# Splitting the feed-forward weights during attention, a two-step product for the last head group, and added filler matmuls in a one-launch decoder layer

### What does this kernel compute?

```python
def layernorm(x): return (x - mean(x)) / sqrt(var(x) + 1e-5)      # over the last axis

# 1. differential attention: 16 query heads on 4 key/value groups, head size 2 x 16, T = 256
q1, q2, k1, k2, v = project(layernorm(x)), rotary on q and k, causal mask
diff = softmax(q1 @ k1.T * s) - lam * softmax(q2 @ k2.T * s)      # s = 16 ** -0.5
out  = diff @ v
out  = groupnorm(out) * gn_w + gn_b      # mean and variance over (tokens, head columns), per head
x    = x + 0.8 * out @ Wo

# 2. each token goes to one of 4 experts by token id; W[e] = ctx_2048[e] is gate, up and down
h = layernorm(x);  x = x + (silu(h @ W[e].T) * (h @ W[e].T)) @ W[e].T

# 3. 8 experts (inner 176), the best 2 of a router, and a shared expert (inner 352, with biases)
h = layernorm(x)
w = top-2 softmax weights of h @ router_w.T
x = x + sum_e w[e] * (silu(h @ gate_w[e]) * (h @ up_w[e])) @ down_w[e] + shared(h)
```

### What was edited?

- The fp32 tiles `sgu`, `gu`, `dn` share their memory with the lo tiles, so the subtraction works in place. `gu_hi` takes the memory of the tiles of the projections (`x_in`, `xt`, `wqkv`, `table`, `rope`, `qk`), which are dead once attention proper runs; `sgu_hi` has its own. Only `dn_hi` and the new `ct_copy` still overlap attention's tiles.
- ScalarE makes hi pieces 0 to 9 inside the loop over head groups, one ahead of it and three in each of groups 1 to 3, ahead of the second exponential block; GpSimd makes lo pieces 0 to 8 there and piece 9 after the group norm. The three `dn` pieces stay in block 2 and behind it. VectorE makes no lo piece any more.
- The row sums of `ct` go from VectorE to ScalarE (copy with accumulation, after the last exponentials). `inv` moves into the PSUM bank of the sums, so the next group's sums wait for `a_inv`.
- `outputs` works in two steps: the products with the first 128 keys wait only for the first four exponential blocks, those with the other 128 for the last two. For the last group it stands ahead of the first group-norm product.
- Fillers: 2 ahead of `outputs(3)`, 10 ahead of the first variance product, 2 ahead of the second mean product, and the residual's product `x_own` moves behind that one; two places with 0 fillers go.

```diff
@@ -78,10 +78,12 @@
         wo = sb("wo", [P, NG, D + 1])
         ct = sb("ct", [P, ND, E1, D + 1])
-        row_sum = sb("row_sum", [P, 1 + NG + ND * E1])
-        sgu = sb("sgu", [P, ND, SI + E2 + SI])
-        gu = sb("gu", [P, E2, ND, 2 * INNER])
-        dn = sb("dn", [P, NCH, D])
+        row_sum = sb("row_sum", [P, 1 + NG])
+        shapes = ("sgu", [P, ND, SI + E2 + SI]), ("gu", [P, E2, ND, 2 * INNER]), ("dn", [P, NCH, D])
+        with ExitStack() as raw:
+            sgu, gu, dn = (raw.enter_context(nc.sbuf_tensor(name, shape, F32)) for name, shape in shapes)
+        sgu_lo, gu_lo, dn_lo = (sb(name + "_lo", shape, F32R) for name, shape in shapes)
+        sgu_hi = sb("sgu_hi", shapes[0][1], F32R)
         bias_in, bias = sb("bias_in", [3, 2, 2 * SI]), sb("bias", [1, D])
         const = sb("const", [P, NCONST])
...
@@ -133,30 +134,34 @@
         passed = sb("passed", [P, 64])
+        with ExitStack() as lead_in:
+            def sb_l(name, shape, dt=F32):
+                return lead_in.enter_context(nc.sbuf_tensor(name, shape, dt))
+            x_in, xt, wqkv = sb_l("x_in", [P, NT, D]), sb_l("xt", [P, ND, T]), sb_l("wqkv", [P, ND, QC + 2 * KC])
+            table, rope, qk = sb_l("table", [P, 2, NT, KC]), sb_l("rope", [P, 2, NT, QC + KC]), sb_l("qk", [P, NT, QC + KC])
+        gu_hi = sb("gu_hi", shapes[1][1], F32R)
         with ExitStack() as attention:
             def sb_a(name, shape, dt=F32):
                 return attention.enter_context(nc.sbuf_tensor(name, shape, dt))
+            sums_t, inv_t = sb_a("sums_t", [P, 2 * T]), sb_a("inv_t", [P, 2 * T])
+            parts_n = sb_a("parts_n", [P, 2, T])
             qt, kt = sb_a("qt", [P, H, T], F32R), sb_a("kt", [P, 2, KV, T], F32R)
             stack_q = sb_a("stack_q", [P, NT, H, 2, 4, DH], F32R)
             stack_k = sb_a("stack_k", [P, NT, KV, 2, 4, DH], F32R)
-            x_in, xt, wqkv = sb_a("x_in", [P, NT, D]), sb_a("xt", [P, ND, T]), sb_a("wqkv", [P, ND, QC + 2 * KC])
-            table = sb_a("table", [P, 2, NT, KC])
-            rope, qk = sb_a("rope", [P, 2, NT, QC + KC]), sb_a("qk", [P, NT, QC + KC])
             probs_0, probs_1 = sb_a("probs_0", [P, 2, REP, 2, T]), sb_a("probs_1", [P, 2, REP, 2, P])
-            sums_t, inv_t = sb_a("sums_t", [P, 2 * T]), sb_a("inv_t", [P, 2 * T])
-            parts_n = sb_a("parts_n", [P, 2, T])
             v = sb_a("v", [P, NT, KC])
         n_whole = HGROUPS[NSPLIT][1]
-        w_shape = ("gu", [P, E2, ND, 2 * INNER]), ("sgu", [P, ND, SI + E2 + SI]), ("dn", [P, NCH - n_whole, D])
-        (gu_hi, sgu_hi, dn_hi), (gu_lo, sgu_lo, dn_lo) = (
-            [sb(name + k, shape, F32R) for name, shape in w_shape] for k in ("_hi", "_lo"))
+        dn_hi = sb("dn_hi", [P, NCH - n_whole, D], F32R)
+        ct_copy = sb("ct_copy", [P, ND, E1, D])
         gate_t, gate_a, hid = sb("gate_t", [P, HID]), sb("gate_a", [P, HID]), sb("hid", [P, HID])
         ht, ht_whole = sb("ht", [P, 2, NCH - n_whole, P], F32R), sb("ht_whole", [P, n_whole, P])
...
         S_RING, B_RING, SUM_BANK, O_BANK = (0, 1, 2), (3, 4, 5), 6, 7
+        inv = bank[:, SUM_BANK, 0:2 * NU]
         XT_BANK, K_BANK, QA_BANK, QB_BANK, V_BANK, KT_BANK = (0, 1), 2, 3, (6, 7), 6, (1, 2)
         DEV_BANK, G_BANK, WO_BANK, WARM_BANK = (0, 4), (1, 3), 0, 2
@@ -279,14 +286,12 @@
                 return gu[:, e, :, :], gu_hi[:, e, :, :], gu_lo[:, e, :, :]
             c0, n = HGROUPS[i - W_DOWN]
             o = slice(at(i - W_DOWN), at(i - W_DOWN) + n)
-            return dn[:, c0:c0 + n, :], dn_hi[:, o, :], dn_lo[:, o, :]
+            return dn[:, c0:c0 + n, :], dn_hi[:, o, :], dn_lo[:, c0:c0 + n, :]
         def at(j):
             return sum(n for _, n in HGROUPS[:j])
-        DVE_PIECES = (2, 3, 8)
         def low_piece(engine, i):
             w, hi, lo = piece(i)
@@ -400,25 +405,32 @@
                                    const[:, C_PLUS_HALF:C_PLUS_HALF + 1].to_broadcast([P, E1 * P]), ALU.mult
                                    ).then_inc(t_routed, 1)
+            def low(i):
+                pool.wait_ge(w_hi, i + 1)
+                low_piece(pool, i).then_inc(w_lo, 1)
             shift(0, 0)
             shift(0, 1)
             for g in range(NG):
                 if g + 1 < NG:
                     shift(g + 1, 0)
+                for i in ((0,), (1, 2), (4, 5), (6, 7))[g]:
+                    low(i)
                 if g > 0:
                     attended(g - 1)
                 if g + 1 < NG:
                     shift(g + 1, 1)
                 if g > 0:
                     own_tokens(g - 1)
+                if g == 0:
+                    pool.wait_ge(b_bias_hi, 1)
+                    pool.tensor_tensor(bias_rows[:, :], bias_rows[:, :].bitcast(F32), bias_in[:, 1, :], ALU.subtract
+                                       ).then_inc(b_bias, 1)
                 if g == 1:
                     routes()
-            def low(i):
-                pool.wait_ge(w_hi, i + 1)
-                low_piece(pool, i).then_inc(w_lo_pool, 1)
-            low(0)
+                    low(3)
+            low(8)
             for k, gs in enumerate(HALVES):
...
@@ -426,7 +438,7 @@
                 pool.tensor_tensor(gtmp[:, 3, gs], gtmp[:, 2, gs], minus_half.to_broadcast([P, gs.stop - gs.start]),
                                    ALU.pow).then_inc(g_var, 1)
             pool.wait_ge(g_y_last, 1)
-            low(1)
+            low(9)
             for k in range(2):
@@ -450,13 +462,8 @@
                 if k == 1:
                     pool.wait_ge(pool_done, 2 * k + 2)
                     pool.tensor_scalar(quarter_sq[:, :], half_sq[:, 1:2], 0.5, None, ALU.mult).then_inc(pool_done, 1)
-                if k == 0:
-                    pool.wait_ge(b_bias_hi, 1)
-                    pool.tensor_tensor(bias_rows[:, :], bias_rows[:, :].bitcast(F32), bias_in[:, 1, :], ALU.subtract
-                                       ).then_inc(b_bias, 1)
-                for i in ((4, 5, 6), (7, 9, *range(W_DOWN, W_DOWN + NSPLIT)))[k]:
-                    low(i)
+                for j in ((0, 1), (2,))[k]:
+                    low(W_DOWN + j)
         @block.scalar
         def _(act):
@@ -533,19 +540,31 @@
             high(3)
             queries(1, query_use(1, 0))
             values()
+            act.wait_ge(s_sgu, 16)
+            high_piece(0)
             for g in range(NG):
                 shifted(g, 0)
                 exps(g, 0)
                 shifted(g, 1)
+                if g == 0:
+                    act.wait_ge(s_bias, 32)
+                    act.activation(bias_rows[:, :], bias_in[:, 0, :], ACT.Copy).then_inc(b_bias_hi, 1)
+                if g == 1:
+                    act.wait_ge(s_gu, 16 * (E2 // 2))
+                for i in (range(0), range(1, 4), range(4, 7), range(7, 10))[g]:
+                    high_piece(i)
                 exps(g, 1)
                 exps(g, 2)
                 if g + 2 < NG:
                     queries(g + 2, query_use(g + 2, 0))
-            act.wait_ge(s_sgu, 16)
-            act.wait_ge(s_gu, 16 * (E2 // 2))
-            act.wait_ge(s_dn, 32)
-            high_piece(0)
-            high_piece(1)
+            act.wait_ge(s_ctx, 16)
+            for c in range(ND):
+                for e in range(E1):
+                    ins = act.activation(ct_copy[:, c, e, :], ct[:, c, e, 0:D], ACT.Copy, scale=1.0 / D,
+                                         accum_out=ct[:, c, e, D:])
+                ins.then_inc(w_mean_ct, 1)
             act.wait_ge(a_ao_last, 1)
             act.activation(own_part[:, NG - 1, 0, :], ao[:, NG - 1, 0:P], ACT.Copy, scale=const[:, C_OWN0:C_OWN0 + 1]
@@ -563,13 +582,10 @@
                 act.wait_ge(b_xc, k + 1)
                 act.activation(xb[:, k, :], bank[:, b, 0:D + 1], ACT.Copy).then_inc(b_x, 1)
-            high_piece(2)
-            act.wait_ge(s_bias, 32)
-            act.activation(bias_rows[:, :], bias_in[:, 0, :], ACT.Copy).then_inc(b_bias_hi, 1)
+            act.wait_ge(s_dn, 32)
             residual(0, WO_BANK)
-            for i in range(3, 7):
-                high_piece(i)
+            high_piece(W_DOWN)
+            high_piece(W_DOWN + 1)
             act.wait_ge(pool_done, 2)
             for h in range(ND):
@@ -578,8 +594,7 @@
                 act.activation(z_tanh[:, cols], bank[:, Z_BANK[h], 0:P], ACT.Tanh, scale=half_b[:, 0:1])
                 act.activation(bank[:, Z_BANK[h], 0:P], bank[:, Z_BANK[h], 0:P], ACT.Square, scale=rstd_b[:, 0:1]
                                ).then_inc(b_act, 1)
-                for i in ((7,), range(8, W_DOWN + NSPLIT))[h]:
-                    high_piece(i)
+            high_piece(W_DOWN + 2)
             act.wait_ge(b_tr, 2)
             act.activation(xnt[:, 0, :, :], bank[:, XN_BANK, 0:D].rearrange("p (c t) -> p c t", c=ND), ACT.Copy
                            ).then_inc(b_xt, 1)
@@ -742,14 +757,14 @@
             def normalise(g):
                 dve.wait_ge(a_sum, g + 1)
```

(93 more changed lines are left out.)

### Where does the old version spend its time?

How to read it: one execution, slowest core, us unless ns; L and a number is a source line. 1 busy time by engine, 2 the same in 40 slices (tenths; PEclk the granted TensorE clock), 3 DMA queues, 4 the chain that set the end, 5 groups by cost and what they waited for, 6 DMA issues and landing times.

```text
span 104.1 us, 1608 instructions; the slowest of 8 cores (101.1 to 104.1 us)
## 1 busy us (share of the span) xinstructions
PE 91.6 (88%) x545; PEld 63.8 (61%) x545; DVE 70.2 (67%) x184; ACT 47.8 (46%) x91; POOL 44.9 (43%) x73
## 2 busy tenths in 40 slices
PE   4989998797999999988949829999987899999990
PEld 1278676684873585455414227849863677999970
DVE  3445899998996985791650676748889565576501
ACT  4010593657761666186092013739893213463410
POOL 5097034211101268035058003626996499991000
PEclk9999999999999999999995795579999859999999
DMA  2989999999980000000000000000000000000001
GB/s 42 207 217 267 312 329 289 343 342 323 338 258 20 0 0 6 0 0 0 0 3 6 0 0 0 3 0 0 0 0 0 6 0 0 3 0 0 0 0 50
DMA packets 5776, 8.76 MB, mean 84 GB/s; under 512 B 420, under 2 KB 4741, under 8 KB 5768
## 3 DMA queue, kind: packets, MB, share of 16 engines
q1 hardware_dynamic: 5768, 8.66, 27.8%
HBM read 8.52 MB, written 0.13 MB: 83 GB/s over the span
## 4 chain that ended last, share of the span: by engine, by line
PE 67%; DVE 18%; DMA 5%; issue 3%; ACT 3%; SPq 1%; POOL 1%; DVEq 0%
PE bank L1046 7%; PE bank L1110 6%; PE bank L1063 6%; PE bank L1281 5%; PE bank L1104 5%; PE bank L1282 5%; DMA wqkv<-dram_wqkv 5%; PE bank L1090 4%; PE bank L1220 4%; PE bank L1230 3%; DVE gu_lo L293 3%; PE bank L1102 3%; PE bank L1113 3%; PE bank L1087 3%; PE bank L1287 2%
## 5 line engine op out<-in xcount | busy, mean ns | idle before, releaser
L519 ACT ACTIVATE probs<-bank 128x512 f32<-128x512 f32 x24 | 13.5, 596 | 13.3 <-PE bank L1104 13.3
L739 DVE TENSOR_REDUCE nmax<-bank 128x2 f32<-128x512 f32 (+1 forms) x24 | 15.4, 681 | 1.2 <-PE bank L1090 1.2
L1104 PE MATMUL bank<-qt,kt 128*128 128x512 f32 x24 | 12.1, 535 | 0.5 <-ACT qt L508 0.5
L1090 PE MATMUL bank<-kt,qt 128*128 128x256 f32 (+1 forms) x32 | 11.6, 426 | 0.0
L1063 PEld LDWEIGHTS bank<-ident_r,stack_q 128*128 128x128 f32 x64 | 8.6, 191 | 2.2 <-DVE stack_q L714 1.6
L1063 PE MATMUL bank<-ident_r,stack_q 128*128 128x128 f32 x64 | 8.8, 271 | 1.0 <-DVE stack_q L714 1.0
L293 POOL TENSOR_TENSOR gu_lo<-gu,gu_hi 128x704 fp32r<-128x704 f32 x5 | 9.0, 1819 | 0.0
L745 DVE STREAM_TRANSPOSE sums_t<-bank 128x512 f32<-128x512 f32 x4 | 2.9, 717 | 8.0 <-PE bank L1113 8.0
L1046 PE MATMUL bank<-wqkv,xt 128*128 128x128 f32 (+1 forms) x32 | 8.1, 416 | 0.2 <-DMA wqkv<-dram_wqkv 0.2
L1028 PE MATMUL bank<-filler 128*128 128x512 bf16 x17 | 6.7, 517 | 1.4 <-DVE filler L646 1.4
L375 POOL TENSOR_SCALAR stack_q<-nmax 128x8 fp32r<-128x8 f32 x8 | 2.2, 278 | 12.8 <-DVE nmax L739 12.8
(11 more groups left out here) (184 smaller groups left out, 219.6 us busy)
## 6 DMA issues: line engine op xcount, KB each, us to landing
gu<-dram_gu SPq DMA_DIRECT2D x4, 704.0 KB, 12.8
dn<-dram_dn SPq DMA_DIRECT2D x1, 1664.0 KB, 18.5
ct<-dram_ctx SPq DMA_DIRECT2D x1, 1024.0 KB, 10.0
sgu<-dram_sgu SPq DMA_DIRECT2D x1, 712.0 KB, 9.0
wqkv<-dram_wqkv SPq DMA_DIRECT2D x1, 512.0 KB, 6.3
wo<-dram_wo SPq DMA_DIRECT2D x1, 512.0 KB, 7.0
x_in<-dram_x SPq DMA_DIRECT2D x1, 256.0 KB, 3.2
wqkv<-dram_wqkv SPq DMA_DIRECT2D x2, 128.0 KB, 5.6
```

Of the source, the lines that this page charges most:

```text
L519: act.activation(prob(g, s, t, l), ring_bank(k).rearrange("p (h s) -> p h s", h=REP), ACT.Exp, scale=DH ** -0.5).then_inc(a_taken, 1)
L739: dve.tensor_reduce(out, score_bank(g, i).rearrange("p (m s) -> p m s", m=n), AX_X, ALU.max, negate=True).then_inc(a_max, 1)
L1090: last = pe.matmul(o[:, j, :, :], qt[:, REP * g + h, t * P:(t + 1) * P], kt[:, :, g, 0:n], start=False, stop=True, skip_group_check=True)
L1104: pe.matmul(o, kt[:, l, g, s * P:(s + 1) * P], qt[:, REP * g:REP * (g + 1), t * P:(t + 1) * P], start=s != t, stop=True, skip_group_check= ...
```

### What were the times without the change?

| of the profiled execution | |
|---|---|
| span of the cores | 101.1 to 104.1 us; the profile is of core 1, with 104.1 us |
| granted TensorE clock, mean by core | 0.934 to 0.983 of full; core 1: 0.934 |
| busy share: PE, PE weight load | 88%, 61% |
| busy share: VectorE (DVE), ScalarE (ACT), GpSimd (POOL) | 67%, 46%, 43% |
| chain that ended last, by engine | PE 67%, DVE 18%, DMA 5%, issue 3%, ACT 3% |
| 24 exponentials of attention (L519) | 13.5 us busy, 13.3 us idle before them, all for products of L1104 |
| hi piece of 704 columns on ScalarE (L525) | 782 ns mean, 8 of them |
| lo piece of 704 columns on GpSimd (L293) | 1,819 ns mean, 5 of them |
| idle of GpSimd ahead of `shift` (L375), of `attended` (L382) | 12.8 us, 11.8 us |

### Faster or slower?

The kernel now needs 7.3% less time.

The changed kernel took 98.38 us (median of 4 runs, 97.73 to 108.69) against 106.38 us for the kernel before: 0.927 of it, with a 95% interval of 0.916 to 0.938, or 8.0 us less. Each ratio is against the kernel before on the same chip; medians are of all runs and, across chips, less exact (the kernel before took 105.69 and 107.46 us on the two chips of the experiments).

A forecast was written before the change was run, and what follows sets the result against it. From the last head group to block 2's end, a chain between TensorE, VectorE and small group-norm products binds; elsewhere TensorE is nearly full. Terms sum to 6.9 us, charges 0.5 and 0.3, slowest core gains about 6: 100.2 us, between 97.8 and 103.2.

The forecast's parts named there:

- The clock in the group norm: Eight `wo` products, 3.77 us at a low clock after idle 2.37 us; ten fillers in that gap would save 2 us.
- The charge of 0.3 us for fillers that outlast their wait: Cost set against the gains, 0.3 us, for filler matmuls on TensorE that run longer than the wait they fill.
- The last group's sums: Behind the last exponentials: first keys' half begun early and first group-norm product moved behind, so sums end about 1.5 us sooner.
- VectorE's late pieces and the `ct` means: Block 2: two late lo pieces hold the second layernorm, 1.4 us; writing `ct` means delays VectorE's second gate step, 0.7 us.
- The clock at the shared expert: From 80 to 85 us the clock is 0.74 after the wait the lo pieces caused; 1.3 us to save.
- The charge for the loop: Cost of 0.5 us for exponentials or shifts coming late, with ten hi and nine lo pieces added in engines' idle time.
- the strongest way to the other side: Loop pieces delay each group over 1.5 us, stalling full TensorE; clock drops anyway, fillers take twice their time: about 109 us.

### Why was the prediction right, and where its sizes were off?

The forecast was 100.2 us, with 97.8 to 103.2 as its range; 98.4 was measured. The direction, the place and the mechanism held, and the gain was put 1.8 us too low: 6.2 of 8.0 us.

**The main cause.** The gain of 8.0 us comes from two places. One is the stretch from the last exponentials to the first residual (`xc`): earlier sums, and a TensorE kept busy enough that its clock stays at 2.4 GHz. With these alone put on the old kernel this stretch went from 13.0 to 9.9 us in the median core (14.8 to 9.9 in the core that had set the time), and the kernel took 0.968 of the time, 3.4 us less. The other is the freeing of VectorE between the gate products and the shared expert. With the moved splitting alone the first stretch stayed at 13.9 us, but from the first residual to the shared expert the kernel took 11.4 us instead of 13.4, and 0.974 of the whole time, 2.7 us less. They add to 6.1 us of the 8.0. The other 1.9 us are not shown to be anything: each of the three ratios is uncertain by 1.0 to 1.2 us, and the traces have no such surplus. Behind the last exponentials the two save 3.8 and 1.8 us alone and 6.2 together in the median core, and 6.3, 3.4 and 8.8 in the core that is longest there.

**The clock in the group norm: mechanism right.** The prediction said that TensorE's idle 2.37 us led to a half clock and that ten fillers in it would save 2.0 us. Taking out all 14 added fillers from the changed kernel brought the idle stretch back at 2.23 us, the granted clock from 1.00 to 0.50 in every one of 8 cores, and the whole stretch behind the last exponentials grew by 2.46 us, the kernel by 2.4. Only the size was off: from the first variance product to the first residual the core that had set the time saved 2.5 us (6.88 to 4.37), the median core 1.7 (from 6.10). The ten fillers took 2.32 us and ended just before the product that they precede could start: from `parts_n` to it 1.92 us, before and after. The charge of 0.3 us for fillers that outlast their wait belonged elsewhere: the two ahead of the sums delay them by 0.4 us (0.76 without them, 1.16 with them), and the bias product and the one old filler now hold the second block's transposes by 0.16.

**The last group's sums: the step that failed most.** The prediction gave 1.5 us to the earlier sums. That is what the chain gives: with the sums in one step and behind the mean product again, and the fillers kept, they come 2.71 us behind the last exponentials instead of 1.16, in all 8 cores. But the slowest core of before took 3.96. Its clock had fallen there as well, behind an idle stretch of TensorE of 1.41 us, and a window that the prediction did not look at shows it (kernel before, core 1, timeline and window):

```profile
54.60 0.35 PE L1137 MATMUL bank<-gmv,centre 128*128 128x3 f32 x2 [1.41 <-DVE gmv L771]
```

```profile
56.00:58.00 2.00, 2.00 (x20) 0.75 (x16) 0.04 (x1) 0.00 (x0) 0.77 (x1) 0.50 0.00 0
```

Eight products of 512 columns took 1.94 us there and take 1.07 now. So this term was 2.8 us in the core that set the time. It was the same in kind, but smaller, in three other cores (3.1 to 3.2 us to the reading of the sums); the last four kept the full clock there and took 2.7. The sign stood in the row that the prediction quoted: 1.94 us for a group whose like takes 1.04 to 1.07 at the full clock.

**VectorE's late pieces and the `ct` means: right.** Foreseen 1.4 and 0.7 us; measured 1.34 (1.38 to 0.04 us from the down products' end to the second layernorm's `xc`) and 0.71 (8.65 to 7.94 us). Their cause lay one step further back than the prediction put it: VectorE was late because it waited for GpSimd. With GpSimd at rest VectorE does four such pieces in 3.29 us; beside GpSimd's own pieces it needed 3.37 for two, the second of which took 2.35 us and ended 0.75 us after GpSimd's. The write of the means of `ct`, 128 x 4 numbers, took 1.28 us and ended 0.1 us after a piece of GpSimd (75.83 us); the same instruction had taken 0.16 us at 72.10. So it seems that the change helps by taking VectorE out of work in SBUF that meets GpSimd's subtractions, more than by the work itself; the old split without that meeting was not tried.

**The clock at the shared expert: right for one core, wrong for the rest.** Foreseen 1.3 us, from the slow window at 80 to 85 us. In the core that set the time it was 1.5 (4.14 to 2.61 us). But only 2 of 8 cores of before had it; the other six took 2.75. With a like wait made again, 1.3 us behind four lo pieces on VectorE, it was again 2 of 8; with the old wait kept and only the early sums and the fillers added to the kernel before 0 of 8; and in the 32 cores of four profiled kernels without that wait it was none. The page of the slowest core shows the unlucky cores, and the prediction took its rows for those of all. That its rows came near the gain all the same is in part luck: the profiled core had three such falls, in the sums, in the group norm and at the shared expert. That the slowest core of before is one with many falls is usual, though: in the five runs of it that count on the chip of most experiments the slowest core had a mean clock of 0.934 or 0.95, and the quickest 0.963 to 0.966.

**The charge for the loop: not incurred.** The prediction charged 0.5 us for exponentials and shifts delayed by ten hi pieces and nine lo pieces. From the first exponential to the last the loop took 31.3 us before and 31.25 after, in every core. ScalarE's timelines, core 1, the kernel before and then the changed kernel, show the pieces inside the old wait:

```profile
51.92 2.09 ACT L519 ACTIVATE probs<-bank 128x512 f32<-128x512 f32 x4 [2.43 <-PE bank L1104]
```

```profile
48.85 0.60 ACT L515 ACTIVATE qt<-bank 128x512 fp32r<-128x512 f32 x1
49.33 2.16 ACT L532 ACTIVATE gu_hi<-gu 128x704 fp32r<-128x704 f32 x3
51.88 2.06 ACT L526 ACTIVATE probs<-bank 128x512 f32<-128x512 f32 x4 [0.40 <-PE bank L1100]
```

Of a wait of 2.43 us the three pieces take 2.16, and 0.40 is left. So the strongest way to the other side, pieces that stall a full TensorE by 1.5 us, did not happen at all.

**Not seen ahead: `inv` in PSUM.** With the splitting left as before, and the sums early, VectorE's multiplication by lambda met a lo piece of GpSimd and took 0.63 us. In the kernel before, whose sums come later than that piece, it took 0.23 us. With `inv` in PSUM it takes 0.23 us too, beside a piece of GpSimd, in each of the 4 head groups of all 8 cores of the changed kernel. So the move into PSUM seems to save 0.4 us that early sums beside a lo piece would else cost in every core; seen against the kernel before it is no gain, but a loss avoided. The changed kernel with `inv` in SBUF was not tried.

### What carries over to other kernels?

Look up the granted clock ahead of costing a dependent chain on TensorE, in windows of a few microseconds around every idle stretch and in more than the slowest core: a group that takes twice the time of its like marks a fall that the averages of the page hide. Short waits are then worth more than their length, and independent work, or fillers cut to the length of the wait, gives that back; fillers ahead of the chain's own next product cost what they outlast it by. When work moves into another engine's waits, compare the length of the piece with the single wait, and not sum with sum, and look whether VectorE's steps on a chain meet GpSimd's long ones in SBUF.

### What did the runs show of the hardware?

- TensorE's clock fell more often the longer the engine had stood idle. Ahead of the first variance product it had 2.0 to 2.8 us idle in the kernel before, without the added fillers, and with the moved splitting alone: the clock fell behind that in 24 of 24 cores. Ahead of the last group's sums it had 1.4 us idle in the kernel before and with the splitting alone: 7 of 16 cores. Where the wait for the second layernorm left 0.9 to 1.3 us idle (kernel before, two-step outputs with fillers alone, four pieces on VectorE) it fell in 4 of 24, which then took 4.1 instead of 2.75 us; behind 0.98 us ahead of the sums in 0 of 8. The same program differs from core to core in this.
- VectorE's fp32 subtraction of 128 x 704 with both inputs in SBUF takes 0.88 us alone, GpSimd's 1.7. When they meet they take turns: VectorE's took up to 2.35 us and GpSimd's up to 2.38, each ending one piece's length or less after the other's. A `tensor_scalar` of 128 x 8 took 0.63 us in SBUF and 0.23 us in PSUM beside such a piece.
- ScalarE's copy of 128 x 256 with a row sum comes as two instructions, 0.44 and 0.22 us. Eight pairs ended 1.24 us ahead of ScalarE's next instruction on core 4, and so off the chain.
